# Graph network on one core: eleven edge spans per four node groups, selection by pieces, half of a normalisation on ScalarE

## The diff under test

Four groups of nodes (2048) are now cut into eleven spans of 184 or 188 nodes, without regard to the borders of groups; the last two groups keep three spans each. A GIN group gathers only the spans that begin in it (3, 3, 3 and 2), into a ring of 22 slots, so that a layer has 270 gathers in place of 294. A span that crosses a border is used by both groups, each with its piece of the span's nodes: 3, 4, 4 and 3 pieces, that is, matmuls, in four groups. The selection is built with one `tensor_scalar` comparison per piece; small steps of the normalisation chain go between them. In the gated layer a group reads from DRAM one block of 128 messages per piece. There the second group of each pair has its first normalisation done as one ScalarE activation of 128x128 for each of four rows, and two VectorE `tensor_tensor` operations of 128x512 (times gamma, plus residual); the first group keeps the eight operations of before. On ScalarE the second normalisation of the older pair moves behind the gate, and half of its second group behind the next transposes' copy. The overlap that makes 98 groups out of 50000 nodes moves from the first group to the last. The rest of the diff is names and semaphores that follow from this.

```diff
@@ -19,15 +19,19 @@
 J = 4
 GROUP = P * J
 GROUPS = -(-N // GROUP)
-OVERLAP = GROUPS * GROUP - N
 BODY = 8
 ROUNDS = GROUPS // BODY
 SLOTS = 4
-SPANS = [(0, 43), (43, 86), (86, P)]
-K = len(SPANS)
-STEP = 43
+SUPER = 4
+PER_SUPER = 11
+TAIL = GROUPS // SUPER * SUPER
+CUTS = [round(SUPER * P * i / PER_SUPER) for i in range(PER_SUPER + 1)]
+TAIL_CUTS = [0, 43, 86, P]
+TAIL_SPANS = TAIL // SUPER * PER_SUPER
+SPANS = TAIL_SPANS + (GROUPS - TAIL) * (len(TAIL_CUTS) - 1)
+STEP = max(c1 - c0 for c0, c1 in zip(CUTS, CUTS[1:]))
 WIDTH = J * STEP
-BLOCKS = -(-GROUPS * K // P)
+BLOCKS = -(-SPANS // P)
 ROW = 200
 ROWS = E // ROW
 SHIFTS = [1 << b for b in range(ROW.bit_length() - 1, -1, -1)]
...
@@ -48,29 +52,53 @@
 def group_base(g):
-    return max(g * GROUP - OVERLAP, 0)
+    return min(g * GROUP, N - GROUP)
+def pieces_at(i):
+    found = []
+    for n, (c0, c1) in enumerate(zip(CUTS, CUTS[1:])):
+        r0, r1 = max(c0, i * P), min(c1, (i + 1) * P)
+        if r0 < r1:
+            found.append((n, r0 - i * P, r1 - i * P, r0 - c0))
+    return found
+PIECES = [pieces_at(i) for i in range(SUPER)]
+TAIL_PIECES = [[(len(TAIL_CUTS[1:]) * i + n, c0, c1, 0) for n, (c0, c1) in enumerate(zip(TAIL_CUTS, TAIL_CUTS[1:]))] for i in range(GROUPS - TAIL)]
+FRESH = [[n for n, _, _, q0 in pieces if q0 == 0] for pieces in PIECES]
+assert [len(TAIL_CUTS[1:])] * (GROUPS - TAIL) == [len(f) for f in FRESH[:GROUPS - TAIL]]
+assert max(len(p) for p in PIECES) == SLOTS
+def span_nodes():
+    spans = []
+    for c in range(TAIL // SUPER):
+        for c0, c1 in zip(CUTS, CUTS[1:]):
+            spans.append((c * SUPER * GROUP + J * c0, c * SUPER * GROUP + J * c1, (c * SUPER + c0 // P) // 2))
+    for g in range(TAIL, GROUPS):
+        for c0, c1 in zip(TAIL_CUTS, TAIL_CUTS[1:]):
+            spans.append((group_base(g) + J * c0, group_base(g) + J * c1, g // 2))
+    assert len(spans) == SPANS
+    return spans
 def constants():
-    starts = np.full(BLOCKS * P, N, np.float32)
-    for g in range(GROUPS):
-        for k, (p0, _) in enumerate(SPANS):
-            starts[K * g + k] = group_base(g) + J * p0
+    starts, ends = (np.full(BLOCKS * P, N, np.float32) for _ in range(2))
+    limits = np.full(BLOCKS * P, AFTER_LAST, np.float32)
+    for n, (first, last, pair) in enumerate(span_nodes()):
+        starts[n], ends[n] = first, last
+        reach = TILE * (pair + 2)
+        if reach < E:
+            limits[n] = reach - P
     rows = np.broadcast_to(starts, (P, BLOCKS * P))
-    ends = np.full(BLOCKS * P, N, np.float32)
-    for g in range(GROUPS):
-        for k, (_, p1) in enumerate(SPANS):
-            ends[K * g + k] = group_base(g) + J * p1
     by_part = starts.reshape(BLOCKS, P).T
     ends_by_part = ends.reshape(BLOCKS, P).T
-    limits = np.full(BLOCKS * P, AFTER_LAST, np.float32)
-    for g in range(GROUPS):
-        reach = TILE * (g // 2 + 2)
-        if reach < E:
-            limits[K * g:K * (g + 1)] = reach - P
     limits_by_part = limits.reshape(BLOCKS, P).T
     local = (J * np.arange(WIDTH // J)[None, :] + np.arange(J)[:, None]).reshape(-1)
     local = np.broadcast_to(local, (P, WIDTH))
...
@@ -120,7 +148,7 @@
         o += BLOCKS
         limits_part = consts[:, o:o + BLOCKS]
         o += BLOCKS
-        local_node = consts[:, o:o + WIDTH].rearrange("p (k j q) -> p k j q", k=1, j=J).to_broadcast([P, K, J, STEP])
+        local_node = consts[:, o:o + WIDTH].rearrange("p (j q) -> p j q", j=J)
         o += WIDTH
         ident = consts[:, o:o + P]
...
@@ -193,7 +221,7 @@
         outt = [sb(f"outt{u}", [P, J, D]) for u in range(SLOTS)]
         index = [sb(f"index{u}", [P, 2, J], I32) for u in range(SLOTS)]
         src_idx, dst_idx = ([i[:, c, :] for i in index] for c in range(2))
-        sel = [sb(f"sel{s}", [P, J, K * STEP]) for s in range(2)]
+        sel = [sb(f"sel{s}", [P, J, P]) for s in range(2)]
         hT = [sb(f"hT{s}", [P, J, P]) for s in range(2)]
         hid = [sb(f"hid{s}", [P, J, P]) for s in range(2)]
...
@@ -322,8 +350,32 @@
             for g in range(last * BODY, GROUPS + lag):
                 step(g // BODY, g % BODY)
+        def in_tail(r, u):
+            return isinstance(r, int) and number(r, u) >= TAIL
+        def span_base(r, u):
+            if in_tail(r, u):
+                return TAIL_SPANS
+            return r * (BODY // SUPER * PER_SUPER) + u // SUPER * PER_SUPER
+        def pieces_of(r, u):
+            return TAIL_PIECES[number(r, u) - TAIL] if in_tail(r, u) else PIECES[u % SUPER]
+        def fresh_of(r, u):
+            return [n for n, _, _, q0 in pieces_of(r, u) if q0 == 0]
+        def ring(u, n):
+            return u // SUPER * PER_SUPER + n
+        def gathered_upto(r, u):
+            return slot_uses(r, u) * (16 * len(FRESH[u % SUPER]))
+        def blocks_upto(r, u):
+            total = slot_uses(r, u) * (16 * len(PIECES[u % SUPER]))
+            return total - 16 * (len(PIECES[u % SUPER]) - len(pieces_of(r, u)))
         def node_rows(dram, r, u):
-            base = group_base(number(r, u)) if isinstance(r, int) else r * (BODY * GROUP) + (u * GROUP - OVERLAP)
+            base = group_base(number(r, u)) if isinstance(r, int) else r * (BODY * GROUP) + u * GROUP
             return dram[bass.ds(base, GROUP), :].rearrange("(p j) f -> p j f", j=J)
         def rows_stored(eng, L):
...
@@ -455,21 +507,25 @@
                 if group is None or L["any"]:
                     return
                 r, u = group
-                v.tensor_copy(src_idx[u % SLOTS][:, 0:K], edge_src[:, bass.ds(number(r, u) * K, K)]).then_inc(L["index"], 1)
+                fresh = fresh_of(r, u)
+                v.tensor_copy(src_idx[u % SLOTS][:, 0:len(fresh)], edge_src[:, bass.ds(span_base(r, u) + fresh[0], len(fresh))]).then_inc(L["index"], 1)
             def stage_tile(tile, C):
                 if tile is None or C["any"]:
                     return
                 v.tensor_copy(index[tile[1]][:], tile_nodes[:, :, bass.ds(unit_number(*tile) * J, J)]).then_inc(C["index"], 1)
-            def build(group, L, s=None):
+            def build(group, L, between=lambda: None):
                 if group is None or L["any"]:
                     return
                 r, u = group
-                into = sel[u % 2][:].rearrange("p j (k q) -> p k j q", k=K)
-                goes_to = dst_local[:, bass.ds(number(r, u) * K, K)].rearrange("p (k j q) -> p k j q", j=1, q=1).to_broadcast([P, K, J, STEP])
-                v.tensor_tensor(into, local_node, goes_to, ALU.is_equal).then_inc(L["built"], 1)
+                for n, r0, r1, q0 in pieces_of(r, u):
+                    goes_to = dst_local[:, bass.ds(span_base(r, u) + n, 1)]
+                    last = v.tensor_scalar(sel[u % 2][:, :, r0:r1], local_node[:, :, q0:q0 + r1 - r0], goes_to, None, ALU.is_equal)
+                    if r1 < P:
+                        between()
+                last.then_inc(L["built"], 1)
             def row_stats(values, stats, done):
                 for t in range(J // 2):
...
@@ -607,8 +663,7 @@
                         dve.wait_ge(L["agg"], upto(*now))
                     stage_index(group_at(r, u, -SLOTS), L)
                     scales.go()
-                    build(group_at(r, u, -2), L)
-                    scales.go(2)
+                    build(group_at(r, u, -2), L, scales.go)
                     if last:
                         dve.wait_ge(L["y"], upto(lr, lu))
                         row_stats(ysum[:, lu], ln_of(lu)["stats"][:, 0, lu % 2], L["stats"])
...
@@ -641,37 +696,35 @@
                     waits.append(("stats", upto(*member(last, 1))))
                 if old := unit_at(r, u, 2):
                     waits.append(("stats2", upto(*member(old, 1))))
+                scales = Scales(mine if chain else None, no, C, 2 * PAIR, waits, off=J)
                 if pair:
-                    build(member(pair, 1), C)
-                scales = Scales(mine if chain else None, no, C, 2 * PAIR, waits, off=PAIR)
-                scales.go(2)
+                    build(member(pair, 1), C, scales.go)
                 moments = mine["stats"][:].rearrange("p n g t (e s) -> p (n g t e) s", s=3)
                 if last:
-                    for i in range(2):
-                        s = member(last, i)[1] % SLOTS
-                        for j in range(J):
-                            c = J * i + j
-                            ins = v.scalar_tensor_tensor(norm1[:, s, j, :], y[:, s, j, :], moments[:, c:c + 1, 1], gamma[:, 0, :], ALU.subtract, ALU.mult)
-                            scales.go(1)
-                        ins.then_inc(C["w"], 1)
+                    a, b = member(last, 0), member(last, 1)
+                    sa, sb_ = a[1] % SLOTS, b[1] % SLOTS
+                    for j in range(J):
+                        scales.go()
+                        ins = v.scalar_tensor_tensor(norm1[:, sa, j, :], y[:, sa, j, :], moments[:, j:j + 1, 1], gamma[:, 0, :], ALU.subtract, ALU.mult)
```

(113 more changed lines are left out.)

## What the kernel has to compute

```python
agg = segment_sum(h[src], dst, N)            # GIN layer, twice
h = relu(relu((h + agg) @ W1 + b1) @ W2 + b2)
x = layernorm(x + h)
gate_logits = x[src] @ Ws + bs + (x[dst] @ Wd + bd) + (a @ Wa + ba)   # gated layer
msg = sigmoid(gate_logits) * (x[src] @ Wm + bm)
agg = segment_sum(msg, dst, N)
upd = silu(concatenate([x, agg], -1) @ W1 + b1) @ W2 + b2
y = layernorm(x + upd) * gamma + beta        # this norm is "the first"
out = layernorm(x + y)
```

## Baseline

| | before |
|---|---|
| time, median of 3 runs | 1511.15 us (1509.76 to 1511.31) |
| profiled execution, its own time | 1510.04 us |
| its span | 1508.2 us |
| granted TensorE clock, mean | 0.972 |
| TensorE busy | 1291.7 us (86%) |
| VectorE busy | 1130.6 us (75%) |
| GpSimd busy | 988.9 us (66%) |
| ScalarE busy | 812.9 us (54%) |
| gathers of the GIN layers, each 294 times | mean 969 ns (first) and 1021 ns (second) |
| comparison that builds a selection, 294 times | mean 689 ns |
| one ScalarE normalising activation of 128x128 | mean 486 ns |

### One profiled run, no edit

One profiled execution on the slowest core, in us unless ns is written; L12 is line 12 of the kernel. 1 busy time (PEld: TensorE's weight loads), 2 busy tenths in 40 slices (PEclk: granted clock), 3 DMA queues, 4 the chain that ended last, 5 costly groups with the idle time before them and its releaser, 6 DMA issues.

```text
span 1508.2 us, 30633 instructions
## 1 busy us (share of the span) xinstructions
PE 1291.7 (86%) x7473; PEld 998.1 (66%) x7473; DVE 1130.6 (75%) x3810; ACT 812.9 (54%) x1668; POOL 988.9 (66%) x1006
## 2 busy tenths in 40 slices
PE   1598888888868988888898289999999999999983
PEld 1476776677757766766676157777777777777762
DVE  5355555555537888888898329999999999999997
ACT  0133333333325666766676346677777777767754
POOL 4677777777757777777776477776666666666300
PEclk9999999999989999999999699999999999999997
DMA  5466666666547777877775356666666666666531
GB/s 75 133 191 192 186 191 189 187 189 191 166 158 249 250 252 235 250 244 244 252 246 185 118 178 201 208 211 202 201 200 199 201 203 204 203 199 206 175 121 68
DMA packets 203376, 292.44 MB, mean 194 GB/s; under 512 B 47248, under 2 KB 86998, under 8 KB 203328
## 3 DMA queue, kind: packets, MB, share of 16 engines
q1 hardware_dynamic: 158784, 226.20, 45.2%
q0 software_dynamic: 31936, 65.52, 16.7%
q10 hardware_dynamic: 12608, 0.20, 0.6%
HBM read 201.91 MB, written 89.87 MB: 193 GB/s over the span
## 4 chain that ended last, share of the span: by engine, by line
PE 46%; DMA 14%; POOL 13%; issue 13%; DVE 9%; ACT 2%; DVEq 1%; POOLq 0%; ACTq 0%; SPq 0%
POOL xsrc L1000 11%; DMA xsrc<-in_x,index 9%; PE bank L826 6%; PE bank L815 5%; PE bank L763 5%; PE bank L801 5%; DMA xsrc<-h,index 5%; PE bank L839 4%; PE bank L860 3%; PE bank L795 3%; PE bank L846 3%; PE bank L851 3%; PE bank L848 3%; PE bank L850 3%; PE bank L766 2%
## 5 line engine op out<-in xcount | busy, mean ns | idle before, releaser
L898 ACT ACTIVATE outt<-ysum,off,rstd 128x128 f32<-128x128 f32 x784 | 321.9, 486 | 95.5 <-DVE off L511 93.7
L1000 POOL DMA_INDIRECT xsrc<-h,index x294 | 300.1, 1021 | 102.0 <-issue 77.7
L1000 POOL DMA_INDIRECT xsrc<-in_x,index x294 | 284.8, 969 | 101.3 <-issue 68.9
L763 PE MATMUL bank<-sel,xsrc 128*128 128x172 f32 (+1 forms) x1176 | 223.1, 325 | 119.2 <-DMA xsrc<-in_x,index 62.0
L1000 POOL DMA_INDIRECT esrc<-x,index x196 | 187.6, 957 | 148.1 <-DVE index L463 70.8
L763 PEld LDWEIGHTS bank<-sel,xsrc 128*128 128x128 f32 x1176 | 179.8, 193 | 146.8 <-issue 116.0
L1000 POOL DMA_INDIRECT edst<-x,index x196 | 197.8, 1009 | 59.7 <-issue 58.8
L476 DVE BATCH_NORM_STATS2 stats<-ysum 128x6 f32<-128x256 f32 x588 | 218.5, 420 | 3.4
L912 ACT ACTIVATE hid<-bank,col_b1a 128x512 f32<-128x512 f32 x98 | 67.4, 688 | 265.1 <-PE bank L771 265.1
L580 DVE COPY hT<-bank 128x512 f32<-128x512 f32 x98 | 67.8, 692 | 189.1 <-PE bank L766 189.1
L472 DVE TENSOR_TENSOR sel<-consts,dst_local 128x516 f32<-128x516 f32 x294 | 202.3, 689 | 0.0
(11 more groups left out here) (131 smaller groups left out, 2383.9 us busy)
## 6 DMA issues: line engine op xcount, KB each, us to landing
xin<-in_x SPq DMA_DIRECT2D x98, 256.0 KB, 3.4
h<-outt SPq DMA_DIRECT2D x98, 256.0 KB, 2.2
xin<-h SPq DMA_DIRECT2D x98, 256.0 KB, 2.9
xres<-in_x SPq DMA_DIRECT2D x98, 256.0 KB, 3.3
x<-outt SPq DMA_DIRECT2D x98, 256.0 KB
xin<-x SPq DMA_DIRECT2D x98, 256.0 KB, 3.4
out_dram<-outt SPq DMA_DIRECT2D x98, 256.0 KB
xsrc<-msgs SPq DMA_DIRECT2D x294, 64.0 KB
```

Source lines behind the costliest of these rows:

```text
L763: te.matmul(acc[:, :, p0:p1], xsrc[u % SLOTS][:, k, :], sel[u % 2][:, :, p0:p1], start=(k == 0), stop=False)
L898: last = a.activation(outt[u % SLOTS][:, j, :], value[:, j, :], ACT.Identity, bias=ln["off"][:, c:c + 1], scale=ln["rstd"][:, c:c + 1])
L1000: g.indirect_dma_start(dest, None, rows, bass.IndirectOffsetOnAxis(ap=index, axis=0)).then_inc(done, 16)
```

## Measured

Run time went down by 3.7%.

| | before | after |
|---|---|---|
| time, median | 1511.23 us (1509.76 to 1513.93) | 1456.02 us (1453.0 to 1459.26) |
| ratio to before | | 0.9633 (95% interval 0.9608 to 0.9658) |
| profiled execution, its own time | 1510.04 us | 1456.56 us |
| its span | 1508.2 us | 1454.7 us |
| TensorE busy | 1291.7 us (86%) | 1298.0 us (89%) |

The change made the kernel 55 us faster. The three stages can be cut apart at GpSimd's gathers. The next two fences are the answers for the line that issues them, before and then after; behind the colon stand shortest, median and longest in ns, then the first and the last start in us.

The account below looks back on a forecast made before the run. The prediction took GpSimd's gathers to bound both GIN layers and TensorE the gated stage. Its terms, -42 + 5 + 2 = -35 us, gave 1476 us, range 1447 to 1505.

Parts of the forecast that it names:

- the loop keeps a third: GIN layers: the four-slot loop of index, gathers, landing and aggregation, with VectorE's new pieces, keeps about a third; -42 us counted.
- 66 us: Both GIN layers: most that dropping 24 of 294 gathers in each could save, at 1.32 and 1.45 us per gather.
- the `tensor_scalar` pieces would stretch the gathers: GIN layers, strongest way to slower: VectorE's pieces stretch every gather by a tenth and eat the gain; slower overall 0.10.
- relief for VectorE there is worthless: Gated stage: gains nothing from less VectorE work, since TensorE is busy for 479.77 of 480 us.
- 5 us for narrow pieces: Gated stage: fourteen pieces replace twelve spans per four groups; a floor per weight tile would add 10 us, +5 taken.
- 2 us for ScalarE's later hidden layer: Gated stage: four more activations of 0.486 us per pair make ScalarE reach the second hidden layer later; +2 us.

## Review

### Why the direction was right and both sizes were too small

**The cause of the gain.** The prediction said that GpSimd's gathers set the pace of the two GIN layers and that 24 of 294 fewer in each would shorten them. That was right. The layers went from 373.2 and 388.5 us to 337.2 and 349.5 us, and with a redundant twelfth gather per four groups put into the changed kernel they were back at 369.0 and 377.8 us, the whole kernel at 1509.9 us. So 60 of the 75 us gained there are the 48 gathers, at 1.25 us each on average, about 0.95 us of work and a gap of 0.30 us.

**The step that failed: "the loop keeps a third".** The prediction took 66 us as the most that the gathers could give and counted only 42, because VectorE's index copy ended just as the gather before it did, which it read as a loop with no slack. Nothing was kept. The sign against that reading was the gap: it is 0.30 us behind an index that came just in time and 0.30 us behind any other gather, so GpSimd never waited. A copy that ends together with a gather is no wait of GpSimd. In the changed kernel, too, longer gaps add up to no more than 1.0 us.

**A term that was mis-sized the other way.** The 66 us came from 1.32 and 1.45 us per gather, from windows that ran past the ends of the layers (418.5 and 820.5 us) into stretches without these gathers. From first to last start it is 373.2/293 = 1.27 and 388.5/293 = 1.33 us, so 62 us. The measured 75 us are more than that, since the gathers also got shorter.

**A gain with its sign turned.** The prediction feared that the `tensor_scalar` pieces would stretch the gathers. They do stretch them, but less than the one `tensor_tensor` comparison that they replace, beside which a gather took for example 1.29 us in place of 0.94. With only that build changed in the old kernel, the same 294 gathers took 2 and 12 us less; in the changed kernel with the twelfth gather they took 4 and 11 us less. That is the other 15 us: 12.6 of them are time that gathers no longer lose beside the build (16.7 us before, 4.1 with the twelfth gather), 2.1 are lost less beside the addition of beta, which no edit touched, and so are chance.

**The gated stage: right in kind, too small.** The prediction said that TensorE fills this stage, so relief for VectorE is worthless there, and allowed 5 us for narrow pieces, half of its own estimate of 10, and 2 us for ScalarE's later hidden layer. The stage lost 16.9 us. With the normalisation put back on VectorE, and ScalarE's order with it, the stage was 5.9 us shorter and the kernel took 1449.34 us, a ratio of 0.9555 (0.9527 to 0.9583) where the change has 0.9633 (0.9608 to 0.9658): moving this work to ScalarE was a loss, not only worthless. The reason in the trace is not the hidden layer but the message: normalisation on ScalarE now lies between two VectorE steps ahead of it. From the start of the transposes ahead of the message matmul to that matmul's start TensorE took 28.8 us over the stage before, 33.4 us after, and 28.9 us with the normalisation put back.

The other 11 us of the stage stay when that is undone. The pieces' matmuls are 8 of them by the chain of waits (1.02 + 0.89 us per pair against 2 x 0.87), and about 2 arise in the first four pairs, where TensorE's granted clock fell to 0.50 more often than before. Whether the clock cost these 2 us, and what the last one is, stays open. The 8 us are argued, not isolated: a split of one span in the old kernel raised its matmuls by 0.15 us per pair, 7 us in all, and lengthened the stage by 2.9 us only, because TensorE then waited 5.6 us less for the message.

**The sum.** -36.0 - 39.0 + 16.9 in the stages, +4.1 in the hand-over to the gated stage, where the same code took 3.6 us less in another trace, and +0.5 elsewhere are the -53.5 us between the two spans. Forecast were -42 + 7 = -35 us: two terms too small, with opposite signs. That the gain was missed by 33 us and the time by only 20 is in part luck.

### What to carry to other kernels

Where one engine's instructions follow each other with the same gap whatever released them, that engine is the pace, and the gain is the count of instructions removed times duration plus gap, with no discount for engines that merely finish in time. Take rates from first to last start of the work itself, not from windows that may cross a stage border. Where another engine is full, moving work between its neighbours can only help if it does not lengthen the one chain that feeds the full engine.

### What was not expected of the hardware

- A large `tensor_tensor` on VectorE (128x512 or 128x516) with both inputs in SBUF prolongs a gather that GpSimd issues meanwhile, from 0.94 us to as much as 1.46 us; all 105 gathers over 1.0 us in the GIN layers of the kernel before ran beside one, and gathers beside one with an input in PSUM stayed at 0.945 us. A `tensor_scalar` comparison of 128x172 prolongs them too, to 1.10 us at most in the first layer.
- Three `tensor_scalar` comparisons in place of one `tensor_tensor`, in a loop of the old kernel, more than doubled the bytes of the instruction queue (0.26 to 0.60 MB): 35 loads of 8 KB from 990 to 1380 us, seven passes of the gated loop, where the old kernel has none. Once in each pass VectorE stopped for about 3 us while such loads came in. In one pass the late message factors then left TensorE idle for 3.62 us, and it came back at a granted clock of 0.50 for over 2 us. The stage was 49 us longer.
